# Second stage of a graph network: the third of four normalisation blocks moved from ScalarE to VectorE

### Which function is being tuned?

```python
def graphconv(h, W, b):                      # first layer, applied twice
    hs = h * rsqrt(max(deg_out, 1))[:, None]
    agg = segment_sum(hs[src], dst, N)
    return agg * rsqrt(max(deg_in, 1))[:, None] @ W + b

h = relu(graphconv(x, W1, b1)); h = relu(graphconv(h, W2, b2))
x = layernorm(x + h)                         # (x - mean) / sqrt(var + 1e-5)
e = relu(concat(x[src], x[dst]) @ We1 + be1) @ We2 + be2
agg = segment_sum(e, dst, N)
x = layernorm(x + x + relu(concat(x, agg) @ Wn1 + bn1) @ Wn2 + bn2)
```

### What does the change do?

In the second stage VectorE normalises blocks 2 and 3 of each group instead of block 3 alone, at the same place of its round, and ScalarE normalises blocks 0 and 1 instead of 0, 1 and 2. Semaphores, buffers and all other stages stay as they are.

```diff
@@ fast_vector, second_body
                     if behind:
                         after(dve, ph.inverted, behind)
                         wait(dve, ph.stored[behind.r], 16 * behind.u)
-                        for i in range(3, B):
+                        for i in range(2, B):
                             last = nc.vector.tensor_scalar(fo[behind.r][:, i, :], fy[behind.r][:, i, :], frs[behind.r][:, i:i + 1], fnm[behind.r][:, i:i + 1],
                                                            ALU.mult, ALU.add)
                         last.then_inc(ph.result_dve, 1)
@@ fast_scalar, normalise
                 def normalise(g, s=s, ph=ph):
                     after(act, ph.inverted, g)
                     wait(act, ph.stored[g.r], 16 * g.u)
-                    for i in range(3 if s == 1 else B):
+                    for i in range(2 if s == 1 else B):
                         last = nc.scalar.activation(fo[g.r][:, i, :], fy[g.r][:, i, :], ACT.Identity,
                                                     scale=frs[g.r][:, i:i + 1], bias=fnm[g.r][:, i:i + 1])
                     last.then_inc(ph.result, 1)
```

### Where does the old version spend its time?

One profiled execution on the slowest core, in us unless ns is written; L12 is line 12 of the kernel. 1 busy time (PEld: TensorE's weight loads), 2 busy tenths in 40 slices (PEclk: granted clock), 3 DMA queues, 4 the chain that ended last, 5 costly groups with the idle time before them and its releaser, 6 DMA issues.

```text
span 1359.0 us, 37255 instructions
## 1 busy us (share of the span) xinstructions
PE 1173.9 (86%) x7085; PEld 875.1 (64%) x7207; DVE 1107.6 (81%) x4422; ACT 981.7 (72%) x2782; POOL 632.1 (47%) x627
## 2 busy tenths in 40 slices
PE   1175999999999687888888389999999999999996
PEld 1151777877887576777777356666666666666663
DVE  6899888888888498899999458887878787878786
ACT  3202677777777498999999547777777777777775
POOL 3082777777700476667767243333333333333300
PEclk9987999999999899999999789999999999999998
DMA  1011577777766588899999535555555555555553
GB/s 38 5 31 42 161 213 206 216 216 208 212 193 188 171 267 271 270 289 287 288 292 291 173 101 169 169 166 169 167 168 166 167 168 166 167 165 169 165 154 108
DMA packets 190951, 245.79 MB, mean 181 GB/s; under 512 B 44075, under 2 KB 96705, under 8 KB 190904
## 3 DMA queue, kind: packets, MB, share of 16 engines
q1 hardware_dynamic: 155576, 209.31, 50.4%
q0 software_dynamic: 18816, 25.76, 7.5%
q10 hardware_dynamic: 16512, 10.23, 2.3%
HBM read 170.22 MB, written 87.77 MB: 190 GB/s over the span
## 4 chain that ended last, share of the span: by engine, by line
PE 65%; DVE 16%; issue 8%; ACT 4%; DMA 4%; SPq 1%; DVEq 1%; ACTq 0%; another core or an unknown queue 0%; POOL 0%; POOLq 0%
PE pA L1457 8%; PE pD L1545 6%; PE pB L1517 6%; PE pC L1553 6%; PE pC L1555 6%; PE pB L1512 6%; PE pC L1457 5%; PE pA L1471 5%; PE pA L1478 3%; PE pA L1485 2%; PE pB L1493 2%; DVE fst L1178 2%; PE pB L1494 2%; DMA t<-srow_tab 2%; ACT z L1332 2%
## 5 line engine op out<-in xcount | busy, mean ns | idle before, releaser
L913 POOL DMA_INDIRECT early<-in_x_dram,sidx x196 | 220.9, 1127 | 125.0 <-issue 92.2
L1512 PEld LDWEIGHTS pB<-w,aT 128*128 128x128 f32 x1568 | 206.0, 192 | 23.3
L1512 PE MATMUL pB<-w,aT 128*128 128x128 f32 x1568 | 206.7, 275 | 3.8
L913 POOL DMA_INDIRECT ga<-hs_tab,sidx x100 | 104.2, 1042 | 132.9 <-DMA hs_tab<-go 84.9
L1295 ACT ACTIVATE go<-early,fnm,frs 128x128 f32<-128x128 f32 x350 | 145.2, 488 | 0.0
L1307 ACT COPY aT<-pA 128x512 f32<-128x512 f32 x196 | 115.2, 588 | 36.9 <-PE pA L1457 31.2
L1295 ACT ACTIVATE late<-early,fnm,frs 128x128 f32<-128x128 f32 x336 | 139.3, 486 | 0.5 <-DVE fnm L1154 0.5
L913 POOL DMA_INDIRECT ga<-x_tab,dense_src x50 | 49.8, 996 | 177.0 <-issue 154.5
L1379 ACT ACTIVATE mT<-pC,bn1c 128x512 f32<-128x512 f32 x98 | 67.4, 687 | 87.8 <-PE pC L1557 44.1
L1238 DVE TENSOR_TENSOR aT<-pC,early 128x512 f32<-128x512 f32 x98 | 67.8, 692 | 72.5 <-PE pC L1457 72.5
L913 POOL DMA_INDIRECT late<-hs_tab,sidx x96 | 100.6, 1048 | 38.1 <-issue 38.1
(11 more groups left out here) (289 smaller groups left out, 2982.9 us busy)
## 6 DMA issues: line engine op xcount, KB each, us to landing
early<-in_x_dram SPq DMA_DIRECT2D x97, 256.0 KB
early<-msg_tab SPq DMA_DIRECT2D x196, 96.0 KB, 2.0
hs_tab<-go SPq DMA_DIRECT2D x50, 256.0 KB
gx<-hs_tab SPq DMA_DIRECT2D x50, 256.0 KB
x_tab<-go SPq DMA_DIRECT2D x50, 256.0 KB
gx<-x_tab SPq DMA_DIRECT2D x50, 256.0 KB
gx<-in_x_dram SPq DMA_DIRECT2D x49, 256.0 KB
out_dram<-go SPq DMA_DIRECT2D x49, 256.0 KB, 2.7
```

The source lines that it names most:

```text
L913: nc.gpsimd.indirect_dma_start(out=dest, out_offset=None, in_=(x, hs_tab, x1_tab)[s][:, :], in_offset=bass.IndirectOffsetOnAxis(ap=index, ...
L1512: last = nc.tensor.matmul(pB[g.b][:, i * P:(i + 1) * P], aT[g.b][:, i * P:(i + 1) * P], (w1 if s == 0 else w2)[:, :], start=False, stop=i ...
```

### What were the times without the change?

| what | value |
|---|---|
| median of 3 runs | 1353.73 us (1352.61 to 1356.19) |
| profiled execution, its own time | 1361.03 us |
| profiled execution, span in the trace | 1359.0 us |
| granted TensorE clock, mean over the span | 0.969 |
| busy over the span: PE / DVE / ACT / POOL | 86% / 81% / 72% / 47% |
| busy from 600 to 650 us (second stage): PE / DVE / ACT / POOL | 43.11 / 46.48 / 49.00 / 35.44 of 50 us |
| transfers from 600 to 650 us | 289 GB/s, DMA engines busy 0.91 |

### Faster or slower?

Change in run time: +0.38%.

| | before | with the change |
|---|---|---|
| median | 1354.63 us (1352.61 to 1356.56, 5 runs) | 1360.10 us (1359.41 to 1361.22, 5 runs) |
| ratio to before | | 1.0038, 95% interval 1.0026 to 1.0050 |
| profiled execution, own time / span | 1361.03 / 1359.0 us | 1360.10 / 1358.2 us |

The change makes the kernel 5.5 us slower, 0.4%. The two spans don't show it, because the profiled execution of before took 1361.03 us, longer than any of its five timed runs (at most 1356.56).

The account below looks back on a forecast made before the run. VectorE was to take over from ScalarE as limit: 3.01 - 0.16 + 0.23 = 3.08 us a group, perhaps 3.04, so 3 to 7 us over 98 groups, less the drain's under 1 us: about +4.5, 1358 us, range 1350 to 1368.

Parts of the forecast that it names:

- ScalarE was the limit and leaves it: Second stage: ScalarE, busy 49.11 of 50 us, loses about 0.39 us a group, from 3.01 to about 2.6 us.
- VectorE's price: Second stage, VectorE's normalising: the second block costs about 0.23 us a group.
- What VectorE could pay with: VectorE's waiting, 8.2 us before the sum and 3.4 us before the one-hot rows: 0.16 us a group over 73 groups.
- this shrinking: VectorE's stretched one-hot instruction, 0.53 us against a mean of 0.38, may partly be a wait and shrink: 3.04 or 3.05 us.
- The round: Second stage, time per group with VectorE as limit: 3.01 - 0.16 + 0.23 = 3.08 us, or 3.04 to 3.05.
- The drain: End of the second stage: gives back under a microsecond, since ScalarE has fewer blocks left to do.
- The other side: VectorE's second block takes 0.15 us, unnamed waits shrink: 2.95 us a group, near 1348 us; faster by over 0.3%: 0.17.

Follow-up runs that it names:

- second profile: The kernel before, unchanged, profiled again to check whether the slow rounds from 520 to 570 us were a passing disturbance: 1354.66 us in the profiled execution.

### Why was the prediction right?

The prediction gave 1358 us, slower by 4.3, with the mechanism that VectorE takes over from ScalarE as the limit. The measured time is 1360.1 us, slower by 5.5.

**Main cause.** With the change VectorE's own instructions set the round, at 3.07 us, where ScalarE had set it at 2.98. The block that VectorE got, block 2, costs more than the time it could use up. Block 2 done on VectorE in addition, with ScalarE left alone, costs 0.37% (0.19 to 0.55), as much as the change, 0.38%. ScalarE's block taken away alone gains 0.84% (0.68 to 1.01), 11.4 us. From there to the full change is one more block on VectorE: 1.0038 - 0.9916 = 0.0122, 16.5 us, or 0.17 us in each of 98 rounds, and the traces have the same, 3.07 - 2.90. So the change buys 11.4 us at ScalarE and pays 16.5 us at VectorE; only the difference is seen.

**ScalarE was the limit and leaves it: right.** It was said to be busy 49.1 of 50 us and to get 0.39 us a round shorter. With the change it is busy 42.1 of 50 and waits half a microsecond before each copy.

**VectorE's price: too low.** The prediction took 0.23 us, the step from the single block to the next start. Behind the second of two blocks that step is 0.256 us: where the loop does not turn, VectorE's next instruction comes 0.231 us after the start of one block and 0.487 us after the start of a pair.

**What VectorE could pay with: right in size, in part by luck.** The prediction counted 0.16 us of idle time a round, 0.11 before its sum of `z` (what ScalarE delivers) and the input rows, and 0.05 before the one-hot rows that it makes for TensorE. Between 580 and 740 us 0.16 us came back, but not all of it was that idle time. The 0.05 is right: it is the turn of VectorE's loop, which delayed the one-hot rows by 0.29 us in every fourth round and now delays them by 0.08. Before the sum 0.07 us was the wait for `z`. The prediction's other idle time there was 2.2 us for a load, in the disturbed stretch. In its place about 0.04 us came from the one-hot rows, whose instruction lasts 0.47 us when a gather of GpSimd has started some 0.6 us earlier and 0.35 otherwise; it was so in 27 of 54 rounds before and in 11 of 52 with the change. The prediction named this shrinking as possible, on top of the 0.16.

**The round: right by two errors that cancel.** The prediction set out from 3.01 us a group, a count of 73 groups in 220 us of the disturbed profile, and came to 3.04 to 3.08. Undisturbed it was 2.98 us before and is 3.07 now, a step of 0.09 us (0.256 - 0.164) where at most 0.07 was forecast. Over 97 rounds that would be 8.7 us; the stage grew by 6.5. About 1.3 us of the difference are rounds of the kernel before that a load delayed in its second profile (one of 3.74 us), and the rest lies in the first and last rounds. That the profile with the change has no such round is chance: the kernel with the block in addition, as slow as the change, has one of 3.76 us.

**The drain: right.** From the last sum to the last normalised block it was 5.45 us before, in both profiles, and is 4.73, so 0.7 us is given back.

**The other side.** The case for a gain was a cheap second block, 0.15 us, and a round of 2.95 us. The block cost 0.256 us. Moving the pair behind the first one-hot rows made the kernel 0.55% slower than before (0.39 to 0.72), no better than the change. The turn of the loop then delays the one-hot rows by 0.41 us, and the other three of four rounds are 3.00 us, with no wait for another engine: that is what VectorE's own instructions need.

### What carries over to other kernels?

When two engines are busy 98% and 93% of a stage, work moved from the first to the second pays only up to the second's waiting: add up its idle time a round, set it against the start-to-start price of the piece there, and take the larger of the two engines' new rounds. Here the free part was 0.16 us and the smallest movable piece 0.26 us. Look at the rounds one by one: a wait that comes exactly once in every turn of an unrolled loop can be the turn itself, whatever releaser the profile names, and it shrinks when longer work stands last in the loop. Look at the spread of the rounds before taking a mean from a profile: a profiled execution 6 us above the median had a stretch of stalls that made the limit look softer than it is.

### What did the runs show of the hardware?

The same block of 128 columns costs 0.23 to 0.26 us on VectorE, start to start, and 0.385 us on ScalarE (three take 1.166 us to the next start, two 0.781). The Trainium skill, in "VectorE: DVE Perf Modes", section "The TRN2 errata — SBUF-src ops pay a fixed extra latency per instruction", says that both engines pay a fixed cost for each instruction that reads from SBUF, whatever its length. By its table a block would be, as an estimate, (58 + 64) / 0.96 = 127 ns on VectorE, at two columns a cycle, and (224 + 128) / 1.2 = 293 ns on ScalarE. The same section says that the 58 comes out too small for a long copy, where about 150 cycles were measured; with 150 the estimate for VectorE is 223 ns. The trace agrees with the order of the two engines and, on VectorE, with the larger figure; ScalarE's block costs more than the table gives, and the measured price decides.

A turn of VectorE's loop takes 0.52 us from the start of its branch to the start of the first one-hot instruction behind it, in each of the 18 turns from 520 to 740 us (0.514 to 0.516 before, 0.522 to 0.523 with the change). It delays VectorE by what the instructions ahead of it don't cover: 0.29 us with one block there, 0.08 with two.

The second of two normalising instructions lasts longer than the first, 340 ns against 315. A larger lengthening, which makes the means of 374 and 404 ns by tile, goes with GpSimd's gathers. Starts and durations in the kernel with block 2 done on VectorE in addition, where the first block is L1191 and the second L1194:

```profile
657.64 1.00 POOL L913 DMA_INDIRECT late<-hs_tab,sidx  x1 [0.30 <-issue]
658.03 0.31 DVE L1191 TENSOR_SCALAR mT<-early,frs,fnm 128x128 f32<-128x128 f32 x1
658.26 0.41 DVE L1194 TENSOR_SCALAR late<-early,frs,fnm 128x128 f32<-128x128 f32 x1
658.51 0.34 DVE L1161 TENSOR_SCALAR late<-iota_b,dcode 128x256 f32<-128x256 bf16 x1
...
660.90 1.00 POOL L913 DMA_INDIRECT ga<-hs_tab,sidx  x1 [0.30 <-issue]
661.02 0.32 DVE L1191 TENSOR_SCALAR mT<-early,frs,fnm 128x128 f32<-128x128 f32 x1
661.25 0.34 DVE L1194 TENSOR_SCALAR go<-early,frs,fnm 128x128 f32<-128x128 f32 x1
661.51 0.48 DVE L1161 TENSOR_SCALAR fhot<-iota_b,dcode 128x256 f32<-128x256 bf16 x1
```

The instruction that starts about 0.6 us behind the start of a gather is the long one, whichever it is. With the change, from 520 to 740 us, 53 second blocks start 0.55 to 0.72 us behind one and last 395 to 413 ns; the other 19 last 336 to 343. One-hot rows last 473 ns on average there and 346 elsewhere, and only behind them does the next instruction start later (0.40 us instead of 0.26). GpSimd's gathers grow at the same time, from means of 1046 and 1041 ns before to 1089 and 1087 ns with the change; GpSimd is not the limit, as it stands idle before them for over 60 of 220 us:

```profile
L913 POOL DMA_INDIRECT late<-hs_tab,sidx x72 | 78.4, 1089 | 31.8 <-issue 31.8
L913 POOL DMA_INDIRECT ga<-hs_tab,sidx x72 | 78.3, 1087 | 32.7 <-issue 32.7
```

The Trainium skill, in "SBUF — State Buffer", section "SBUF: two separate sides", describes a pair of ports that VectorE's two-port instructions and GpSimd take in turn, the loser waiting for the whole of the other's instruction. The lengthening on both sides would fit a shared port, but it is 0.06 or 0.13 us beside a gather of 1.0 us and never the whole of it. No run here took GpSimd's work away, so the cause is not shown.
